# Attention to experts in a transformer block on one core: a new order of all engines, and filler matmuls

### Which function is being tuned?

```python
x = x + xattn(layernorm(x), ctx, mask)
x = x + attn(layernorm(x), Wqa, Wqb, Wkva, Wkvb, Wout)     # ... heads ... @ Wout
x = x + ffn(layernorm(x), gate_w, w1, b1, w2, b2, wd, wu, sw1, sb1, sw2, sb2, swd, swu)

def ffn(xt):
    probs = softmax(xt @ gate_w); top_p, top_i = top_k(probs, 2)
    for k in range(2):
        e = top_i[:, k]
        onehot = one_hot(e, 8)
        pos = (cumsum(onehot, axis=0) - 1)[token, e]        # place in the expert's buffer
        keep = pos < 40
        buf[e, pos] = xt where keep
        h = gelu(buf @ w1 + b1)
        y = h @ w2 + b2 + gelu(buf @ wd) @ wu
        out += y[e, pos] * keep * top_p[:, k]
    sh = gelu(xt @ sw1 + sb1) @ sw2 + sb2 + gelu(xt @ swd) @ swu
    return out + 0.2 * sh
```

### What does the change do?

On VectorE the residual, statistics and scale are done tile by tile, and the first tile starts on a new semaphore, `wout_tile`, as soon as the last head's products into it are done. ScalarE splits the first weight half ahead of the square roots, and drains and copies tile by tile; the second half (0, 1) is now split ahead of the gate's result. Four memsets move to GpSimd; the one of `gate_swd` is cut to the columns that no load fills. The copies and differences of the gather's rows (`fN_s`) and of the products' tokens (`hT_s`) are made by tile and in another order. TensorE does the three position products inside the first shared half, ahead of its last 8 products. TensorE gets filler products, whose result isn't used: 17 ahead of the second norm's transposes, and 8, 3 and 2 around those of the third.

```diff
-            layernorm_sd(2)
-            layernorm_drain(2, 1.0, fT)
-            act.wait_ge(ln_h_ready[2], NT)
-            nc.scalar.activation(fN_s[0], fN, ACT.Copy).then_inc(fN_hi_done, 1)
-            act.wait_ge(lnT_act[2], NT)
-            act.wait_ge(lnT_dve[2], NT)
-            for t in range(NT):
+            def drain(t, a):
+                act.wait_ge(lnT_ps[2], 2 * t + a + 1)
+                nc.scalar.activation(fT[:, 4 * a:4 * a + 4, t * P:(t + 1) * P],
+                                     ps[:, 2 * t + a, :].rearrange("p (c q) -> p c q", c=4), ACT.Copy).then_inc(lnT_act[2], 1)
+            def tokens_hi(t):
                 nc.scalar.activation(hT_s[0][:, :, t * P:(t + 1) * P], fT[:, :, t * P:(t + 1) * P], ACT.Copy)\
                     .then_inc(norm_hi, 1)
+            def rows_of_tile_hi(t):
+                act.wait_ge(ln_h_ready[2], t + 1)
+                nc.scalar.activation(fN_s[0][:, t, :], fN[:, t, :], ACT.Copy).then_inc(fN_hi_done, 1)
             act.sem_inc(gelu_done, 1)
+            act.wait_ge(wout_used, H)
             half(0, 0)
+            for t in range(NT):
+                act.wait_ge(ln_var_ready[2], t + 1)
+                nc.scalar.activation(ln_sd[:, t:t + 1], ln_var[:, t:t + 1], ACT.Sqrt).then_inc(ln_sd_ready[2], 1)
+            drain(0, 0)
+            drain(0, 1)
+            act.wait_ge(lnT_act[2], 2)
+            tokens_hi(0)
+            rows_of_tile_hi(0)
+            drain(1, 0)
+            act.wait_ge(lnT_act[2], 3)
+            act.wait_ge(lnT_dve[2], 1)
+            tokens_hi(1)
+            rows_of_tile_hi(1)
+            half(0, 1)
             act.wait_ge(gate_ps, 1)
             nc.scalar.activation(logT, ps[0:E, 4, 0:TOK], ACT.Copy).then_inc(logT_ready, 1)
-            half(0, 1)
             act.wait_ge(g_neg_ready, 1)
...
                                             ALU.subtract).then_inc(wout_lo_done, 1)
-            dve.wait_ge(wout_used, H)
-            for t in range(NT):
+            def residual(t):
                 for a in range(2):
                     xs = x_sb[:, t, a * HALF:(a + 1) * HALF]
-                    last = nc.vector.tensor_tensor(xs, xs, ps[:, 2 * t + a, :], ALU.add)
-                    last.then_inc(x2_ready, 1)
-            dve.wait_ge(x2_ready, NT * 2)
+                    nc.vector.tensor_tensor(xs, xs, ps[:, 2 * t + a, :], ALU.add).then_inc(x2_ready, 1)
+            def tile_stats(t):
+                dve.wait_ge(x2_ready, 2 * t + 2)
+                for a in range(2):
+                    last = nc.vector.bn_stats(ln_st[:, t, a, :], x_sb[:, t, a * HALF:(a + 1) * HALF])
+                link(last)
+                link(nc.vector.bn_aggr(ln_mv[:, t, :], ln_st[:, t, :, :].rearrange("p a s -> p (a s)")))
+                nc.vector.tensor_scalar(ln_var[:, t:t + 1], ln_mv[:, t, 1:2], EPS, None, ALU.add).then_inc(ln_var_ready[2], 1)
+            def tile_normal(t):
+                dve.wait_ge(ln_sd_ready[2], t + 1)
+                link(nc.vector.reciprocal(ln_rs[:, t:t + 1], ln_sd[:, t:t + 1]))
+                nc.vector.tensor_scalar(fN[:, t, :], x_sb[:, t, :], ln_mv[:, t, 0:1], ln_rs[:, t:t + 1],
+                                        ALU.subtract, ALU.mult).then_inc(ln_h_ready[2], 1)
+            dve.wait_ge(wout_tile, 1)
+            residual(0)
+            tile_stats(0)
+            dve.wait_ge(wout_used, H)
+            residual(1)
+            nc.vector.memset(gate_swd[:, :, E:AR], 0.0).then_inc(gate_zeroed, 1)
+            tile_normal(0)
+            tile_stats(1)
+            tile_normal(1)
...
                     add_expert(e, (2, 3))
+                    dve.wait_ge(pads_set, 4)
                     dve.wait_ge(comb_added, 4 * e + 4)
...
-            nc.vector.memset(gate_swd, 0.0).then_inc(gate_zeroed, 1)
             dve.sem_inc(parts_added, 1)
...
             dve.sem_inc(hid_ready, 1)
-            layernorm(2, fN)
-            nc.vector.memset(ga_st[3 * AR:3 * AR + 2, :].bitcast(F32), 1.0)
-            nc.vector.memset(gs[AR:AR + 1, :], 1.0)
-            nc.vector.memset(ct_e[:, :].bitcast(F32), 0.0)
-            nc.vector.memset(y_all[:, NT * E * SLOTS:4 * HALF].bitcast(F32), 0.0)
-            nc.vector.memset(tok_w_e[:, :], 0.0)
-            layernorm_drain(2, 1.0, fT)
-            dve.wait_ge(fN_hi_done, 1)
-            nc.vector.tensor_tensor(fN_s[1], fN, fN_s[0].bitcast(F32), ALU.subtract).then_inc(fN_lo_done, 1)
-            dve.wait_ge(norm_hi, NT)
-            for t in range(NT):
+            def tokens_lo(t):
+                dve.wait_ge(norm_hi, t + 1)
                 at = (slice(None), slice(None), slice(t * P, (t + 1) * P))
                 nc.vector.tensor_tensor(hT_s[1][at], fT[at], hT_s[0][at].bitcast(F32), ALU.subtract).then_inc(norm_lo, 1)
+            nc.vector.memset(tok_w_e[:, :], 0.0)
+            tokens_lo(0)
+            dve.wait_ge(lnT_ps[2], 4)
+            nc.vector.tensor_scalar(fT[:, 4:8, P:2 * P], ps[:, 3, :].rearrange("p (c q) -> p c q", c=4), 1.0, None, ALU.mult)\
+                .then_inc(lnT_dve[2], 1)
             dve.wait_ge(b1T_ready, 1)
             half(0, 0)
+            tokens_lo(1)
+            def rows_of_tile_lo(t):
+                dve.wait_ge(fN_hi_done, t + 1)
+                nc.vector.tensor_tensor(fN_s[1][:, t, :], fN[:, t, :], fN_s[0][:, t, :].bitcast(F32), ALU.subtract)\
+                    .then_inc(fN_lo_done, 1)
+            rows_of_tile_lo(0)
             dve.wait_ge(log_ps, 1)
...
             link(nc.vector.tensor_scalar(far[:, :, :], flat, -1000.0, 1000.0, ALU.mult, ALU.add))
-            half(0, 1)
+            rows_of_tile_lo(1)
             dve.wait_ge(pos_ps, 1)
...
                     .then_inc(sel_ready, 1)
+            half(0, 1)
+            for c in range(NC):
+                dve.wait_ge(gather_ps, c + 1)
+                nc.vector.tensor_copy(xs_all[:, c, GROUP:2 * GROUP], ps[:, 2 * (c % 2) + 1, 0:GROUP]).then_inc(all_dve, 1)
+            expert_rows_lo(0)
+            half(0, 2)
             for t in range(NT):
...
                                                in1=tok_w1[:, t, :], op0=ALU.mult, op1=ALU.add)
-            for c in range(NC):
-                dve.wait_ge(gather_ps, c + 1)
-                nc.vector.tensor_copy(xs_all[:, c, GROUP:2 * GROUP], ps[:, 2 * (c % 2) + 1, 0:GROUP]).then_inc(all_dve, 1)
-            expert_rows_lo(0)
-            half(0, 2)
             dve.wait_ge(combT_ready, 4)
...
+        @block.gpsimd
+        def _(pool):
+            pool.wait_ge(wout_used, H)
+            pool.wait_ge(x2_ready, NT * 2)
+            nc.gpsimd.memset(ct_e[:, :].bitcast(F32), 0.0).then_inc(pads_set, 1)
+            pool.wait_ge(pads_set, 1)
+            nc.gpsimd.memset(y_all[:, NT * E * SLOTS:4 * HALF].bitcast(F32), 0.0).then_inc(pads_set, 1)
+            pool.wait_ge(pads_set, 2)
+            nc.gpsimd.memset(ga_st[3 * AR:3 * AR + 2, :].bitcast(F32), 1.0).then_inc(pads_set, 1)
+            pool.wait_ge(pads_set, 3)
+            nc.gpsimd.memset(gs[AR:AR + 1, :], 1.0).then_inc(pads_set, 1)
         @block.tensor
...
+            def fill(bank, count):
+                for _ in range(count):
+                    mm(ps[:, bank, 0:TOK], cst[:, 0:P], b1T[:, 0:TOK], start=True, stop=True)
             def layernorm_turn(n, hN=hN):
                 for t in range(NT):
+                    if n == 2:
+                        fill(6, 3 if t else 8)
                     pe.wait_ge(ln_h_ready[n], t + 1)
...
                         last.then_inc(lnT_ps[n], 1)
-                pe.wait_ge(lnT_act[n], NT)
-                pe.wait_ge(lnT_dve[n], NT)
+                if n == 2:
+                    fill(6, 2)
+                    pe.wait_ge(lnT_act[n], 3)
+                    pe.wait_ge(lnT_dve[n], 1)
+                else:
+                    pe.wait_ge(lnT_act[n], NT)
+                    pe.wait_ge(lnT_dve[n], NT)
...
+            fill(4, 17)
             layernorm_turn(1)
...
                 for t in range(NT):
+                    if g == H - 1 and t == 1:
+                        last.then_inc(wout_tile, 1)
                     for part, wpart in ((0, 0), (1, 0), (0, 1)):
...
             pe.sem_inc(w_used, SPLIT)
+            def positions():
+                pe.wait_ge(onehot_ready, 1)
+                n = E * TOPK
+                mm(ps[:, 2, 0:n], upperb[:, :], onehotb[:, 0, :], start=True, stop=True)
+                mm(ps[:, 2, n:2 * n], onesb[:, :], onehotb[:, 0, :], start=True, stop=False)
+                mm(ps[:, 2, n:2 * n], upperb[:, :], onehotb[:, 1, :], start=False, stop=True).then_inc(pos_ps, 1)
...
                                 pe.wait_ge(w_lo_done, NHALF * e + n + 1)
+                                if j == 1 and isinstance(e, int) and e == 0 and n == 0:
+                                    positions()
                             for c in range(NC):
...
                 if n == COMBINE:
+                    pe.wait_ge(pads_set, 4)
                     pe.wait_ge(sgelu_done, e + 1)
...
             half(0, 0)
```

(10 more changed lines are left out.)

### Where does the old version spend its time?

One profiled execution on the slowest core, in us unless ns is written; L12 is line 12 of the kernel. 1 busy time (PEld: TensorE's weight loads), 2 busy tenths in 40 slices (PEclk: granted clock), 3 DMA queues, 4 the chain that ended last, 5 costly groups with the idle time before them and its releaser, 6 DMA issues.

```text
span 1250.8 us, 19640 instructions
## 1 busy us (share of the span) xinstructions
PE 1178.7 (94%) x7362; PEld 930.8 (74%) x7362; DVE 932.6 (75%) x954; ACT 808.8 (65%) x1002; POOL 0.2 (0%) x4
## 2 busy tenths in 40 slices
PE   4997999977999999999999999999999999999998
PEld 3446577757877877887778788877877787788775
DVE  4213344456799879978996998799789969996995
ACT  1110343325878678868876886878588867877792
POOL 0000000000000000000000000000000000000000
PEclk9997999999999999999999999999999999999998
DMA  7506000072799989989998999899989989998990
GB/s 260 234 1 269 0 1 1 1 216 81 269 334 373 320 288 347 367 288 310 360 354 272 339 365 349 266 347 362 318 296 335 372 272 330 355 351 283 333 361 35
DMA packets 206991, 331.89 MB, mean 265 GB/s; under 512 B 15722, under 2 KB 165565, under 8 KB 206190
## 3 DMA queue, kind: packets, MB, share of 16 engines
q1 hardware_dynamic: 206958, 331.44, 77.3%
HBM read 330.36 MB, written 1.05 MB: 265 GB/s over the span
## 4 chain that ended last, share of the span: by engine, by line
PE 70%; ACT 10%; DVE 10%; issue 8%; DMA 1%; SPq 0%; DVEq 0%; ACTq 0%
PE ps L1211 12%; PE ps L1200 9%; PE ps L1241 7%; PE ps L1205 7%; PE ps L1224 7%; PE ps L1216 6%; ACT w_hi L517 6%; DVE w_lo L806 5%; PE ps L1128 4%; PE ps L1022 2%; PE ps L993 2%; ACT late L550 2%; PE ps L1100 1%; DVE x_sb L799 1%; PE ps L1068 1%
## 5 line engine op out<-in xcount | busy, mean ns | idle before, releaser
L806 DVE TENSOR_TENSOR w_lo<-raw,w_hi 128x2048 fp32r<-128x2048 f32 x288 | 655.4, 2287 | 115.4 <-ACT w_hi L517 115.1
L517 ACT ACTIVATE w_hi<-raw 128x2048 fp32r<-128x2048 f32 x288 | 541.1, 1907 | 80.1 <-PE ps L1241 25.6
L1200 PE MATMUL ps<-xs_hl,w_hi 128*128 128x160 f32 x2048 | 325.2, 255 | 0.0
L1200 PEld LDWEIGHTS ps<-xs_hl,w_hi 128*128 128x128 f32 x2048 | 316.2, 189 | 5.3
L1205 PE MATMUL ps<-w_lo,xs_hl 128*80 128x256 f32 x1024 | 293.7, 287 | 12.9 <-DVE w_lo L806 12.9
L1205 PEld LDWEIGHTS ps<-w_lo,xs_hl 128*80 128x80 f32 x1024 | 154.6, 151 | 28.9 <-DVE w_lo L806 24.6
L1211 PE MATMUL ps<-w_hi,hid_hi 128*80 128x512 f32 x512 | 162.3, 398 | 9.0 <-DVE hid_lo L822 9.0
L1211 PE MATMUL ps<-w_hi,hid_lo 128*80 128x512 f32 x512 | 160.0, 393 | 0.0
L1216 PE MATMUL ps<-w_lo,hid_hi 128*80 128x512 f32 x512 | 139.1, 393 | 0.0
L550 ACT ACTIVATE late<-late,b_e 128x80 f32<-128x80 f32 x256 | 71.8, 353 | 86.5 <-DVE late L819 86.5
L1216 PEld LDWEIGHTS ps<-w_lo,hid_hi 128*80 128x80 f32 x512 | 75.6, 148 | 42.9
(11 more groups left out here) (233 smaller groups left out, 1272.3 us busy)
## 6 DMA issues: line engine op xcount, KB each, us to landing
raw<-in_L_ffn_w_dram SPq DMA_DIRECT2D x256, 1024.0 KB, 6.6
raw<-in_L_ffn_sw_dram SPq DMA_DIRECT2D x32, 1024.0 KB, 7.7
ring<-in_L_attn_Wout_dram SPq DMA_DIRECT2D x4, 2048.0 KB, 15.2
ring<-in_ctx_dram SPq DMA_DIRECT2D x2, 2048.0 KB, 9.3
ring<-in_L_attn_Wkvb_dram SPq DMA_DIRECT2D x1, 4096.0 KB, 24.0
ring<-in_L_attn_Wqb_dram SPq DMA_DIRECT2D x1, 3072.0 KB, 17.6
late<-in_L_ffn_wu_dram SPq DMA_DIRECT2D x24, 128.0 KB
arena<-in_L_attn_Wkva_dram SPq DMA_DIRECT2D x1, 1280.0 KB, 16.4
```

The lines of the kernel that those rows point to most:

```text
L517: nc.scalar.activation(w_s[0][:, n % SPLIT, :], raw[:, n % RAW, :], ACT.Copy).then_inc(w_hi_done, 1)
L806: nc.vector.tensor_tensor(w_s[1][:, n % SPLIT, :], raw[:, n % RAW, :], w_s[0][:, n % SPLIT, :].bitcast(F32), ALU.subtract).then_inc(w_lo_d ...
L1200: last = mm(two_parts[:, x, j].rearrange("p h s -> p (h s)"), hi[:, c, j * P:(j + 1) * P], xs_hl[:, c].rearrange("p h s -> p (h s)"), star ...
```

### What were the times without the change?

| quantity | value |
|---|---|
| median of 3 runs | 1253.68 us (1252.59 to 1258.39) |
| time of the profiled execution | 1252.57 us |
| its span | 1250.8 us |
| TensorE (PE) busy | 1178.7 us, 94% of the span |
| VectorE (DVE) busy | 932.6 us, 75% |
| ScalarE (ACT) busy | 808.8 us, 65% |
| GpSimd (POOL) busy | 0.2 us |
| TensorE idle ahead of the second norm's transposes | from 93.6 to 102.3 us |
| last head's product ends | 272.8 us |
| table load of ScalarE ahead of the square root | 1.28 us, at 268.4 |
| gate product | starts at 284.6 us, 3.64 us long |
| first shared product (half 0, 0) | starts at 290.0 us |
| gather | starts at 299.8 us |
| first w1 product (half 0, 1) | goes on steadily from 313.3 us |
| chain that ended last | PE 70%, ACT 10%, DVE 10%, issue 8%, DMA 1% |

### What was expected?

Between attention and experts a chain through all engines was taken as the limit, elsewhere mostly TensorE; 1253.7 - 4.6 (order) - 2.3 (second norm's fillers) = 1246.8 us, range 1243.0 to 1251.0.

### What happened to the run time?

Faster: a run takes 0.61% less time than it did.

| | before | after |
|---|---|---|
| median | 1254.05 us (6 runs, 1252.59 to 1258.39) | 1246.86 us (6 runs, 1245.50 to 1247.51) |
| ratio to before | | 0.9939 (95% interval 0.9929 to 0.9950) |
| profiled execution, its span | 1252.57 us, 1250.8 us | 1247.50 us, 1245.7 us |
| TensorE busy | 1178.7 us | 1188.7 us |

The account below looks back on a forecast made before the run.

Parts of the forecast that it names:

- a chain through all engines: Between attention and experts: this, not TensorE, limits, 17.2 us to the shared product and 27 to the gather; cuts reach the end.
- The replay of the new order with the old durations: After the last head: gate product near 283.3 instead of 284.6, shared product 288.2 instead of 290.0, gather 295.1 instead of 299.8.
- 4.6 was counted: Between attention and experts: the new order's gain, 4.6 us, with the gather and what follows keeping their lengths.
- the gather would keep its 9.7 us: Ahead of the experts: the gather starts earlier, and its length stays 9.7 us.
- the fillers' length: Ahead of the second norm's transposes: seventeen fillers of 0.216 us each end near 97.2 and leave 5 us idle.
- 2.3 us was counted: Second norm: gain from the fillers, as the clock may fall or hold; at the full clock 3.8 us would go.
- the way to a slower kernel: Thin fillers hold neither clock: gate product and transposes 3.6 and 1.8 us more, memsets stretch statistics; 1257 us, slower 0.03.
- The memsets on GpSimd: Part of the slower case: GpSimd's memsets stretch VectorE's statistics by two or three.
- 4.6 + 2.3: The sum's two gains: 4.6 us between attention and experts, 2.3 us from the fillers at the second norm.

### Why was the prediction right, and where a step of it was wrong?

The kernel took 1246.86 us where 1246.8 was predicted, with a ratio of 0.9939 to before. Two causes show in its trace. The larger is the stretch from the last head's product to the first product of the experts' own weights (w1), 4.74 us shorter (40.46 to 35.72): 2.5 us of that come from the new order alone (38.00 us with every filler taken out), and 2.2 from the 13 fillers at the third norm, as taking out just those gives 37.94. The other is the clock at the second norm, 3.42 us (22.06 to 18.64), and the 17 fillers bring it alone: added to the kernel before, with nothing else, they give 18.65 us.

- That a chain through all engines, and not TensorE, is the limit ahead of the experts, and that what is cut there reaches the end, was right: the stretch that follows, 911 us long, grew by only 0.5 us.
- The replay of the new order with the old durations was close. Counted from the last head's product, the gate product was put at 10.5 us, the first shared product at 15.4 and the gather at 22.3; they started at 10.5, 14.8 and 21.9. (The prediction's own starts of the gather give a gain of 4.7 us, where 4.6 was counted.) The table load does stand between the first weight copy and the square root, 1.28 us long. The Trainium skill, "ScalarE: Activation LUTs", section "What ACT_TABLE_LOAD costs", gives about 1283 ns for a load, which the trace agrees with, and a further 1380 ns for a drain, which this trace does not show: the load begins at 273.16, 0.02 us after the copy, and the square root at 274.45, where the load ends.
- That the gather would keep its 9.7 us was slightly wrong: it took 10.0, as VectorE's subtraction of the second half, moved behind the selection, holds up the first drain. Moving it was still right: with it back ahead of the positions the gather started 2.2 us later, and the stretch was 39.14 us.
- The positions inside the shared product bring 0.86 us of the 4.74: put behind it, the stretch was 36.58 us. The rest of the order (the first tile under the last head, the early weight copy, the drains by tile) was only measured as a whole.
- The step that failed is the fillers' length. They were taken as 0.216 us each, 3.7 us in all, which would leave TensorE idle for 5 us, so that the clock may fall or hold; 2.3 us was counted, between nothing and the 3.8 us of the full clock. An fp32 product leaves two records of 0.22 us in the trace, and the equal projection from which the figure was read has 16 products in 32 records. Seventeen fillers last 7.6 us, 0.7 us of idling is left, and the clock holds. With 8 fillers, which last as long as 17 were thought to, the stretch was back at 22.02 us and the kernel took 1249.87 us, 3.0 more. So the term was 3.4 and not 2.3 us.
- The value of the fillers at the third norm was never a term of the sum: the replay silently ran the gate product at the full clock, and named their failure only as the way to a slower kernel, priced at 5.4 us. Without them the gate product took 5.83 us instead of 3.64, which is the whole of the 2.2 us; the transposes at half clock cost nothing, as ScalarE was the chain beside them. The kernel was still faster than before (1248.22 us).
- The memsets on GpSimd, which were feared to stretch VectorE's statistics by two or three, held it up by tenths at most: the statistics of a tile took 1.27 us beside them and 1.28 without, and the scale of a tile 0.96 against 0.81 us. What they did cost was given no term: VectorE's wait for them, repeated in each of the 8 expert rounds, takes 0.07 us of the chain each time and makes up the 0.5 us by which the rounds grew. All kernels with the new order have these 0.5 to 0.9 us there (911.51 to 911.93 against 910.99 and 911.06 with the old order); the two above 911.6 also have a slower product just ahead of the last shared one (3.98 and 4.03 us instead of 3.63).
- The terms add up to 4.74 + 3.42 - 0.53 = 7.6 us against 7.2 by the medians. That the total came out so near is partly luck: 4.6 + 2.3 stood for 4.74 + 3.42, and 0.5 us were given back over the expert rounds.
- The medians split the gain otherwise than the stretches do. The order without fillers took 1249.98 us, 3.9 less than the kernel before, with the 17 fillers it took 1248.22, 1.8 less again, and with all of them 1246.86, 1.4 less again; the stretches have 2.5, 3.6 and 2.2 us. The 17 fillers alone took 2.0 us off by the medians, with an interval that takes in no gain at all. What each cause does where it acts is shown by the traces; its share of the time is not known to better than some 2 us, and why the order's share is larger in the times stays open.

### What carries over to other kernels?

An order that starts TensorE's work sooner after a wait may start it at half clock; price the first products behind the wait at both clocks, and count fillers in the records that one product leaves. Cheap products that nothing else waits for can pay in a long wait whose next product is on the chain; here they had to last nearly to its end (0.7 us short of it held the clock, some 4.6 us short lost it). A wait that is needed once should not stand in a loop. Small changes are read from stretches cut at the same instructions, not from the time of one execution.

### What did the runs show of the hardware that was not expected?

- The clock's fall isn't tied to one length of idling. It came 4.7 us after the last product at the third norm before (0.84 over 272 to 280), 3.0 us at the second norm before (0.65 over 96 to 98, behind a product that ended at 93.6), 2.2 us after the last of 8 fillers, and once about 1 us after TensorE had begun again behind 3.1 us of idling (0.58 over 294 to 296, with a gather that began at 293.33). Before, 3.4 us of idling ahead of the gather (296.4 to 299.8) brought no fall. The Trainium skill, "TensorE: Matmul & The Clock Gate", section "What's actually happening", says that the same kernel has a varying number of slow products from run to run, by the phase of the activity monitor at the kernel's start. These traces agree: the same four products of the first scores, at 22.6 and 22.7 us, took 3.03 us in the kernel before and 3.61 in the kernel after (granted clock 0.77 and 0.50 over 24 to 26).
- It also falls with no idling near it. In the kernel after it was 0.57 over 1218 to 1222 us with TensorE busy throughout, which cost 1.57 us in the last shared product; four of the eight traces have 12.35 to 13.86 us there, four have 11.09 to 11.10. The end of the cross-attention moves too, between 93.0 and 95.4 us, with code that is the same in all eight. Between the kernels before and after the granted clock goes with it; in three others it reads 1.00 over 20 to 28 us, though the same four products take 2.96 to 3.58 us there, so for those the cause stays open. Such places can outweigh an edit of 1 us: between the kernel after and the one with the positions behind the half they differ by 4.0 us, and the latter has the shorter time with the longer stretch.
